# Where the norm's chunks stand between the last attention units and the feed-forward part of a layer

## What was changed

Only two chunks are turned ahead of the last units; the other six, and all eight turnings back, stand after the last unit's output product. The steps of ScalarE and VectorE are called one by one in a matching order. The turned chunks now go round four banks (0, 1, 2, 4), and those turned back use 5, 6, 7 and 3. The first feed-forward product waits for six written chunks. In each feed-forward step the value product stands ahead of the gate product; this also holds for the one feed-forward part between the two families.

```diff
@@ pe_back
-            if back_ready and n == 0:
+            if back_ready and n == 3:
                 back_ready(pe)
@@ Norm.program: act_body and dve_body are dissolved
-        def act_body(act, n):
-            act_guess(act, n + 1)
-            act_square(act, n + 2)
-            act_write(act, n - 1)
-
-        def dve_body(dve, n):
-            dve_newton(dve, n)
-            dve_sum(dve, n + 1)
-            dve_scale(dve, n)
...
@@ Ffn.program
         def pe_body(pe, k):
+            pe_value(pe, k + 1)
             pe_gate(pe, k + 2)
-            pe_value(pe, k + 1)
             pe_down(pe, k - 1)
@@ windowed_family, norm_of and ffn_of
-                                    bias=ffn.vec[:, 1:2], out=m.hn, before=layer, turned_banks=(0, 1) * 4, back_banks=run.free_banks,
+                                    bias=ffn.vec[:, 1:2], out=m.hn, before=layer, turned_banks=(0, 1, 2, 4) * 2, back_banks=(5, 6, 7, 3, 5, 6, 3, 3),
...
-                return ffn.program(m.xb, m.xa, ACT.Gelu, before=layer, chunk_ready=lambda eng, n: eng.wait_ge(norm.s_out, CH * layer + n + 1))
+                return ffn.program(m.xb, m.xa, ACT.Gelu, before=layer, chunk_ready=lambda eng, n: eng.wait_ge(norm.s_out, CH * layer + max(n + 1, 6)))
@@ windowed_family, tensor
                         n.pe_turn(pe, 0)
                         n.pe_turn(pe, 1)
-                        for i in range(3):
+                        for i in range(4):
                             run.pe(pe, layer, UNITS + i)
-                            n.pe_turn(pe, 2 * i + 2)
-                            n.pe_back(pe, 2 * i)
-                            if i < 2:
-                                n.pe_turn(pe, 2 * i + 3)
-                                n.pe_back(pe, 2 * i + 1)
-                        run.pe(pe, layer, UNITS + 3)
-                        n.pe_turn(pe, 7)
-                        n.pe_back(pe, 5)
+                        for c in range(2, CH):
+                            n.pe_turn(pe, c)
+                            n.pe_back(pe, c - 2)
                         n.pe_back(pe, 6)
                         for k in range(-2, KS + 1):
                             f.pe_body(pe, k)
@@ windowed_family, scalar
-                        for c in range(-2, 2):
-                            n.act_body(act, c)
+                        n.act_square(act, 0)
+                        n.act_square(act, 1)
+                        n.act_guess(act, 0)
                         run.act(act, layer, UNITS)
-                        for c in range(2, 4):
-                            n.act_body(act, c)
+                        n.act_guess(act, 1)
                         run.act(act, layer, UNITS + 1)
-                        for c in range(4, CH):
-                            n.act_body(act, c)
+                        for c in range(2, CH):
+                            n.act_square(act, c)
+                            n.act_write(act, c - 2)
+                            n.act_guess(act, c)
+                        n.act_write(act, 6)
                         act.preload_act_table(ACT.Gelu)
@@ windowed_family, vector
-                        for c in range(-1, 2):
-                            n.dve_body(dve, c)
+                        n.dve_sum(dve, 0)
+                        n.dve_sum(dve, 1)
                         run.dve(dve, layer, UNITS)
-                        for c in range(2, 4):
-                            n.dve_body(dve, c)
+                        for c in range(2):
+                            n.dve_newton(dve, c)
+                            n.dve_scale(dve, c)
                         run.dve(dve, layer, UNITS + 1)
-                        for c in range(4, 6):
-                            n.dve_body(dve, c)
                         run.dve(dve, layer, UNITS + 2)
-                        for c in range(6, CH):
-                            n.dve_body(dve, c)
+                        n.dve_sum(dve, 2)
+                        for c in range(2, CH):
+                            n.dve_sum(dve, c + 1)
+                            n.dve_newton(dve, c)
+                            n.dve_scale(dve, c)
```

More of the change, by code:

```diff
@@ L291, in pool_edges @@
                 nc.gpsimd.tensor_copy(s.edge[:, seq, 1:P], buf[:, at:at + P - 1]).then_inc(s.s_edge, 1)
-        return NormProgram(pe_turn, pe_back, act_body, act_write, dve_body, pool_edges)
+        return NormProgram(pe_turn, pe_back, act_square, act_guess, act_write, dve_sum, dve_newton, dve_scale, pool_edges)
     def phase(self, kind, terms=None, src=None, gain=None, bias=None, out=None, out_at=0, out2=None, sp_work=None):
@@ L321, in _ @@
                 for n in range(-2, CH + 1):
-                    run.act_body(act, n)
+                    run.act_guess(act, n + 1)
+                    run.act_square(act, n + 2)
+                    run.act_write(act, n - 1)
             @block.vector
@@ L326, in _ @@
                 for n in range(-1, CH):
-                    run.dve_body(dve, n)
+                    run.dve_newton(dve, n)
+                    run.dve_sum(dve, n + 1)
+                    run.dve_scale(dve, n)
         m.phase_end()
-NormProgram = namedtuple("NormProgram", "pe_turn pe_back act_body act_write dve_body pool_edges")
+NormProgram = namedtuple("NormProgram", "pe_turn pe_back act_square act_guess act_write dve_sum dve_newton dve_scale pool_edges")
 class Ffn:
@@ L981, in back_bank_free @@
         def back_bank_free(eng, layer):
-            done(eng, s.s_v_copied, (layer + 1) * UNITS - 1)
+            done(eng, s.s_output_added, (layer + 1) * UNITS - 1)
         def products_ended(sp, layer):
@@ L1009, in act_start @@
             act_body(act, layer, -1)
-        return Program(UNITS, G, 0, 0, 0, -1, pe_body, act_body, dve_body, pool_body, sp_shift, tile_added, early_steps_ended, back_bank_free, products_ended, (2,) * 8,
+        return Program(UNITS, G, 0, 0, 0, -1, pe_body, act_body, dve_body, pool_body, sp_shift, tile_added, early_steps_ended, back_bank_free, products_ended,
                        pe_early, dve_early, act_stage_early, act_squares_early, act_start)
-Program = namedtuple("Program", "units per_tile pe_first act_first dve_first pool_first pe act dve pool shift tile_added early_steps_ended back_bank_free products_ended free_banks "
+Program = namedtuple("Program", "units per_tile pe_first act_first dve_first pool_first pe act dve pool shift tile_added early_steps_ended back_bank_free products_ended "
                      "pe_early dve_early act_stage_early act_squares_early act_start")
@@ L1426, in back_bank_free @@
         def back_bank_free(eng, layer):
-            done(eng, s.s_less_maxima, (layer + 1) * UNITS - 1)
+            done(eng, s.s_output_added, (layer + 1) * UNITS - 1)
         def products_ended(sp, layer):
@@ L1454, in act_start @@
             act_guess(act, layer * UNITS)
-        return Program(UNITS, G, -1, 0, -1, 0, pe_body, act_body, dve_body, pool_body, sp_shift, tile_added, early_steps_ended, back_bank_free, products_ended, (5,) * 5 + (2,) * 3,
+        return Program(UNITS, G, -1, 0, -1, 0, pe_body, act_body, dve_body, pool_body, sp_shift, tile_added, early_steps_ended, back_bank_free, products_ended,
                        pe_early, dve_early, act_stage_early, act_squares_early, act_start)
```

## What the kernel has to compute

```python
def attn_layer(x, Wqkv, qs, ksc, Wo):
    qkv = x @ Wqkv
    ...
    q = l2norm(q) * qs
    k = l2norm(k) * ksc
    ...
    out = local_attention(q, k, v)
    ...
    return out @ Wo

def ffn_layer(x, g, bln, W1, b1, W2, b2):
    mu = x.mean(-1, keepdims=True)
    var = ((x - mu) ** 2).mean(-1, keepdims=True)
    xn = (x - mu) / jnp.sqrt(var + 1e-05) * g + bln
    hg = xn @ W1 + b1
    a, gate = jnp.split(hg, 2, -1)
    return a * jax.nn.gelu(gate, approximate=False) @ W2 + b2

for i in range(DEPTH):
    x = attn_layer(shift_tokens(x), Wqkv[i], q_scale[i], k_scale[i], Wo[i]) + x
    x = ffn_layer(shift_tokens(x), ln_g[i], ln_b[i], W1[i], b1[i], W2[i], b2[i]) + x
```

## Baseline

| | before |
|---|---|
| median of 3 runs | 5425.61 us (5424.62 to 5426.44) |
| the profiled execution's own time | 5425.12 us |
| its span in the profile | 5423.3 us |
| granted TensorE clock, mean | 0.953 of full speed |
| TensorE matmuls (PE) busy | 4861.9 us, 90% |
| VectorE (DVE) busy | 3687.2 us, 68% |
| ScalarE (ACT) busy | 3516.7 us, 65% |
| GpSimd (POOL) busy | 2962.3 us, 55% |

### Its profile

The page is one execution under the profiler, slowest core; times in us unless marked ns, Lnnn a source line. Parts: engine busy times, 40 slices in busy tenths (PEclk is TensorE's granted clock), DMA queues, the critical chain, the costliest instruction groups (busy, mean ns, idle before and its releaser), DMA issues. The chain is left out here.

```text
span 5423.3 us, 196981 instructions
## 1 busy us (share of the span) xinstructions
PE 4861.9 (90%) x79590; PEld 3202.4 (59%) x79590; DVE 3687.2 (68%) x5907; ACT 3516.7 (65%) x7828; POOL 2962.3 (55%) x3685
## 2 busy tenths in 40 slices
PE   3888879998999899988999899989999778798997
PEld 1333357774777557764777467765776434575674
DVE  2777757873888467865888378756877344794983
ACT  3566668873888468864888378855887333673763
POOL 0000058881888368863888188845887000781870
PEclk7899999999999999999999999999999988899999
DMA  2100021110111111110111011110111000110110
GB/s 88 36 26 25 9 67 40 39 39 21 42 39 40 32 31 39 39 31 29 43 40 39 23 40 40 39 38 25 40 39 36 22 1 28 38 35 15 37 33 32
DMA packets 164458, 188.68 MB, mean 35 GB/s; under 512 B 49615, under 2 KB 117356, under 8 KB 162156
## 3 DMA queue, kind: packets, MB, share of 16 engines
q1 hardware_dynamic: 163564, 176.13, 12.1%
HBM read 41.60 MB, written 8.39 MB: 9 GB/s over the span
## 5 line engine op out<-in xcount | busy, mean ns | idle before, releaser
L906 POOL TENSOR_TENSOR arena<-arena 128x1024 f32<-128x1024 f32 x384 | 904.9, 2356 | 15.0 <-issue 5.5
L651 PE MATMUL psum<-arena 128*128 128x512 f32 x1536 | 747.7, 610 | 56.1 <-DVE arena L840 32.7
L912 POOL TENSOR_TENSOR arena<-arena,att_rinv 128x1024 f32<-128x1024 f32 x384 | 730.5, 1902 | 55.9 <-POOL arena L906 1.3
L823 ACT ACTIVATE arena<-psum 64x256 f32<-64x256 f32 x1536 | 581.1, 378 | 256.7 <-PE psum L733 241.6
L528 POOL TENSOR_TENSOR arena<-arena,att_scale_qk 128x352 f32<-128x352 f32 x64 | 56.8, 926 | 1171.0 <-PEq L2303 596.5
L866 DVE TENSOR_REDUCE att_den<-arena 128x8 f32<-128x512 f32 x384 | 263.4, 686 | 433.3 <-ACT arena L800 433.3
L742 PEld LDWEIGHTS psum<-arena 128*128 128x128 f32 x3072 | 400.9, 191 | 174.9 <-issue 174.9
L848 DVE TENSOR_REDUCE att_ssq<-arena 128x16 f32<-128x1024 f32 x384 | 464.3, 1209 | 54.7 <-ACT arena L769 54.4
L840 DVE TENSOR_TENSOR arena<-psum,arena 128x512 f32<-128x512 f32 x768 | 490.5, 680 | 0.0
L917 POOL TENSOR_TENSOR arena<-arena,att_rden 128x512 f32<-128x512 f32 x384 | 400.7, 1044 | 151.6 <-DVE att_rden L869 151.6
L1837 DVE TENSOR_REDUCE arena<-psum 128x1 f32<-128x512 f32 (+3 forms) x768 | 380.1, 550 | 137.7 <-PE psum L1740 112.1
(11 more groups left out here) (207 smaller groups left out, 10590.8 us busy)
## 6 DMA issues: line engine op xcount, KB each, us to landing
arena<-arena SPq DMA_DIRECT2D x768, 64.0 KB, 2.0
arena<-arena SPq DMA_DIRECT2D x1536, 32.0 KB, 1.9
arena<-arena SPq DMA_DIRECT2D x128, 128.0 KB, 2.3
arena<-parts SPq DMA_DIRECT2D x384, 32.0 KB
arena<-in_L_wqkv SPq DMA_DIRECT2D x6, 1536.0 KB, 6.3
xres<-xa SPq DMA_DIRECT2D x32, 256.0 KB, 2.3
parts<-arena SPq DMA_DIRECT2D x16, 384.0 KB, 2.9
arena<-in_L_wo SPq DMA_DIRECT2D x6, 512.0 KB, 7.3
```

The source lines that it names most:

```text
L651: mm = nc.tensor.matmul(ps[:, side, :], s.h[:, tile % NT, :], att.wqkv[:, at:at + GW], start=True, stop=True, skip_group_check=True)
L823: ins = nc.scalar.activation(dst, src, ACT.Copy)
L906: nc.gpsimd.tensor_tensor(flat(s.qkr[:, n % 2, :, :]), flat(s.cos[:, :, :]), flat(s.sin[:, :, :]), ALU.add).then_inc(s.s_rotated, 1)
L912: nc.gpsimd.tensor_tensor(qk, qk, s.rinv[:, :].unsqueeze(2).to_broadcast([P, 2 * GH, HD]), ALU.mult).then_inc(s.s_normalised, 1)
```

## Expected

It saw no full engine between attention and feed-forward, only a chain of short steps across engines with norm chunks queued in program order. 6 x 12 + 2 x 5 + 8 = 90 us gave 5335 us, range 5295 to 5380.

## Measured

Change in run time: -2.3%.

The kernel after takes 5296.35 us, median of 4 runs (5286.04 to 5301.26), against 5425.11 us for the kernel before on the same chip: a ratio of 0.9765, 95% interval 0.9745 to 0.9785, or 128.8 us less. The stretches are cut at the start of a layer's first turned product, at the start of its first feed-forward product and at the end of the part's last addition; their lengths come from the windows view.

A forecast was written before the change was run, and what follows sets the result against it.

The forecast's parts named there:

- The reason that the prediction gave: Last L0 units: division and add wait for VectorE and ScalarE on norm chunks; two chunks ahead gains 28 us, mostly paid back.
- the price of failing: Every layer: six chunks hardly overlap, about 7 us each; feed-forward starts some 11 us later, about 5510 us; slower, chance 0.03.
- The L0 term: Six L0 layers, attention units to feed-forward: the feed-forward part starts near 1252, 12 us earlier in each layer.
- The L1 term: Two L1 layers: last division about 9 us sooner, less chunks moved behind, leaves some 5 us a layer.
- Value first: Start of nine feed-forward parts: a due product partly fills a 3.07 us gap, about 0.9 us each, 8 us in all.

## Looking back

### Why the prediction held in direction and fell short in size

The prediction summed three terms: 72 us from the six L0 layers, 10 us from the two L1 layers and 8 us from putting the value product first, 90 us in all, 5335 us with a range down to 5295. The time came out at 5296.35 us, inside the low end by 1.35 us, which is less than the runs differ among each other. Of the profiled 127.8 us, the stretches from a layer's first turned product to its feed-forward part gave 69.7 in L0 and 20.4 in L1, the feed-forward parts gave 32.5 and the rest 5.2. So the first term came out, the second was half and the third at most a third of what the runs showed, and the reason given for the first was not the main one.

**The main cause** is the banks for the turned chunks. Before, there were two, so TensorE could not turn a chunk until VectorE had scaled the one two places ahead; it sat idle 73.9 us in all for that, and since it works in program order, the last attention units behind the turn waited too. The kernel after with only the turned chunks put back on two banks took 5389.22 us. That is 32.7 us less than the kernel before on the same chip, no more than the value product gives when it alone is put first (32.2 us). Its L0 stretches from the first turned product to the feed-forward part were 321.8 us, near the 328.2 us of before instead of the 258.5 us after. The kernel before with only a third such bank in L0 took 5365.80 us instead of 5424.96, and its L0 stretches 273.3 us. So one bank in the old order took 54.9 us off them, where the whole change took 69.7. In the kernel with that bank the wait for the scaling fell from 73.9 to 9.4 us. The banks for chunks turned back gave nothing: with one instead of four the time was 5293.48 us.

**The reason that the prediction gave** for L0 is the step that failed in mechanism: that the last units wait for VectorE and ScalarE to work through chunks, and that calling fewer chunks ahead frees them. They did wait for a chunk's scaling on VectorE, but by way of a bank on TensorE: in the first layer before, TensorE sat idle for 5.29 us ahead of the third chunk, and VectorE itself sat idle for 6.55 us ahead of the last unit's maxima, waiting for TensorE. With a third bank and the order untouched the last addition came 39.8 us after the first turned product instead of 48.9. What the prediction said of this addition was right: about 22 us after the first turned product, 22.2 us measured. But with the new order and two banks this addition was just as early, and the L0 stretches were only 6.4 us shorter than before, for the six chunks behind it then came every 5.30 us instead of 2.98. The order moves the chunks; that they run densely is the banks' doing. The prediction priced a chunk by TensorE's work alone, 2.3 or 4.3 us, which holds only where no bank is waited for, and it did not say so. It named the price of failing, chunks that hardly overlap, without tying it to the banks. How much the new order adds to enough banks is open: 273.3 us with three banks and the old order in L0 against 258.5, 250.5 and 248.8 us in three kernels with four and the new one, which is 15 to 25 us for the order and the fourth bank together. Four banks in the old order weren't tried, since in L0 the last units and the chunks turned back hold the others.

**The L0 term**, 12 us a layer, came out at 11.6 us, in part by luck. Six chunks with filling and draining were put at 23 us behind the last addition; they took 20.5 us in the first layer. (23 us from the expected 1230 would be 1253 and not the 1252 that was used, one us a layer.) The split was wrong: three of six chunks were expected at the slower pace of TensorE, while its granted clock was 0.96 there. In return TensorE sat idle for 5.3 us ahead of turning back, for the scaling, which the prediction had only as some 3 us of filling and draining.

**The L1 term**, 5 us a layer, was mis-sized: it came out at 10.2 us. The last division came 14.3 us after the first turned product instead of 25.8 us, 11.5 us sooner where 9 us were expected, and the chunks behind the last addition took 19.0 and 16.8 us in the two layers, less than the 20.5 us in the first of L0. Here too the banks decide: with the new order and the turned chunks on two banks the two L1 stretches together took 105.7 us, where they took 102.9 before and 82.5 after.

**Value first** is the term that was mis-sized most: 8 us expected, one product of 0.9 us moved into a wait in each of nine parts. Alone, in the kernel before, it gave 32.2 us (5424.96 to 5392.81); taken out of the kernel after, it cost 24.6 us. The start of a part is a chain and not a product. With the gate first, the first value product stood behind the second gate product, which waits until ScalarE has read the one gate bank; so the first gated tile started late, and the second value product waited for that tile in turn. In the kernel with the gate first again, the first gated tile started 5.04 us after the first product, in the timeline of that kernel:

```profile
1247.74 1.02 PE L372 MATMUL psum<-hn,ffn_w 128*114 128x512 f32 x2
...
1250.77 3.93 PE L372 MATMUL psum<-hn,ffn_w 128*114 128x512 f32 x8 [2.01 <-ACT arena L412]
...
1252.78 0.75 DVE L422 SCALAR_TENSOR_TENSOR arena<-psum,ffn_vec,arena 114x512 f32<-114x512 f32 x1 [4.40 <-PE psum L372]
...
1256.67 1.94 PE L372 MATMUL psum<-hn,ffn_w 128*114 128x512 f32 x4 [1.54 <-ACT arena L412]
```

and in the kernel after 3.10 us after it:

```profile
1247.27 1.88 PE L372 MATMUL psum<-hn,ffn_w 128*114 128x512 f32 x4
...
1250.30 3.00 PE L372 MATMUL psum<-hn,ffn_w 128*114 128x512 f32 x6 [1.15 <-ACT arena L412]
1250.37 0.75 DVE L422 SCALAR_TENSOR_TENSOR arena<-psum,ffn_vec,arena 114x512 f32<-114x512 f32 x1 [2.46 <-ACT arena L412]
...
1255.28 1.08 PE L372 MATMUL psum<-hn,ffn_w 128*114 128x512 f32 x2 [0.68 <-ACT arena L412]
```

Over all nine parts TensorE sat idle ahead of gate and value products for 15.7 us in the kernel after (12.4 for ScalarE, 3.3 for VectorE) instead of 36.2 us with the gate first (28.2 and 8.0), 20.5 us less; the parts were 23.3 us shorter.

**Not in the prediction**: the denser norm helps the feed-forward parts too. With the gate first, they took 640.8 us before and 631.6 us behind the new order and banks of the norm. This goes with the granted clock at their start, in the first layer 0.75 before, where TensorE had sat idle ahead of turning products for up to 5.29 us at a time, and 1.00 behind the new norm. The new order isn't needed for it, nor the wait for six written chunks: the kernel before with only a third bank in L0 has 632.9 us, a clock of 1.00 at the start of the first part, and 71.0 to 71.1 us for each of the first five L0 parts instead of 72.5 to 72.9; its L1 parts, without the bank, are as before. So the gains overlap, and 32.2 us for the value product alone became 24.6 us on top of the rest.

### What to carry to other kernels

Where an engine in program order waits for the last reader of a buffer ahead of work that doesn't need that buffer, count the buffers before the order is changed: here one more bank in the old order gave most of what the new order with four banks gave in L0 (54.9 of 69.7 us), and the kernel with the new order and the old banks was no faster than the one with the value product first alone (5395.91 and 5392.81 us). Price a pipeline's step by the longest loop through its buffers and not by its busiest engine alone. And look at the first steps of a stage as a chain: one product put ahead of another there took about 3 us off each of nine starts, though in the steady part a step took 2.58 us in either order.

### What the runs showed of the hardware that was not expected

VectorE's small refining steps took about five times as long while GpSimd scaled the tables of the next layer, which after the change falls into the norm's chunks. GpSimd in the timeline after:

```profile
1234.71 7.11 POOL L522 TENSOR_TENSOR arena<-arena,att_scale_qk 128x352 f32<-128x352 f32 x8 [14.87 <-DMA att_scale_qk<-in_L_scale_qk]
```

VectorE in the same timeline, ahead of it and within it:

```profile
1232.96 0.16 DVE L257 SCALAR_TENSOR_TENSOR arena<-arena 128x4 f32<-128x4 f32 x1
1233.15 0.16 DVE L260 SCALAR_TENSOR_TENSOR arena<-arena 128x4 f32<-128x4 f32 x1
...
1235.69 0.85 DVE L257 SCALAR_TENSOR_TENSOR arena<-arena 128x4 f32<-128x4 f32 x1
1236.58 0.85 DVE L260 SCALAR_TENSOR_TENSOR arena<-arena 128x4 f32<-128x4 f32 x1
...
1238.07 0.68 DVE L243 TENSOR_REDUCE arena<-arena 128x4 f32<-128x512 f32 x1
```

Steps with two inputs in SBUF went from 0.16 to 0.85 us; the sum (line 243), with one, stayed at 0.68 us. One more such step took 0.89 us at 1218.97, beside the division of 1.07 us that GpSimd started at 1218.77. The Trainium skill, page "SBUF — State Buffer", section "Who interferes with whom", says that a VectorE instruction with two SBUF inputs contends with a GpSimd instruction that reads SBUF, while one with at most one SBUF input does not, outside the two-port performance modes; this trace agrees with both. Two chunks of the first layer lose about 2 us each to it. That the tables' work is the cause was not tested by moving it.
